# Order and loads of the K and Q projections at the start of an eight-core layer

### Which function is being tuned?

```python
q = xn @ Wq.T + bq;  k = xn @ Wk.T + bk;  v = xn @ Wv.T + bv
q = q * t + rotate_every_two(q) * t        # t: sine/cosine table
k = k * t + rotate_every_two(k) * t
attn = softmax(q @ k.T / sqrt(512)) @ v
h = qlinear(layernorm(xn) * gamma + beta, w1, b1)   # ternary weights, 8-bit activations
ffn = qlinear(gelu(h), w2, b2)
out = x + attn + ffn
```

### What was edited?

K of blocks 0 and 1 precedes Q of block 0, so the order on TensorE becomes K0 K1 Q0 K2 Q2 K3 K4 Q4 K5 K6 Q6 K7. `xnT` is assigned so that block 0 keeps its buffer for Q0. In block 0 each tile gets its own square root, scale and shift as soon as its statistics stand; the other blocks have one for four tiles. The first table is loaded only when all transposes of block 0 have landed, and Wq only when the last x tile of block 1 is in, with the table of block 1 between its pieces. The tables of blocks 1, 3 and 5 have a second place, `tabx`, in the part of `xn` that block 7 fills; ScalarE's normalisation of block 7 waits until K5 is evicted. VectorE's statistics are placed anew between the evictions.

```diff
@@ -45,9 +45,22 @@
     return (8 * (t // 4) + t % 4) * 128
 
 
-def group0(b):
-
-    return 8 * b + 8 * ((b + 1) // 2)
+
+
+K_FIRST = tuple(8 * u for u in (0, 1, 3, 5, 6, 8, 9, 11))
+Q_FIRST = {0: 16, 2: 32, 4: 56, 6: 80}
+
+XNT_FREE = (0, 0, 16, 24, 40, 48, 64, 72)
+
+
+def xnT_of(b):
+
+    return b if b < 2 else (b + 1) % 2
+
+
+def xnT_use(b):
+
+    return sum(xnT_of(a) == xnT_of(b) for a in range(b + 1))
 
 
 def chunk(i):
@@ -55,7 +68,7 @@
     return i // 2 + 4 * (i % 2)
 
 
-NG = group0(NB)
+NG = 96
 RING = (0, 1, 2, 3, 6, 7)
 
 
@@ -116,6 +129,7 @@
...
         tabs = [at(f"tabs{i}", 192 + 2 * i, [128, 512], F32) for i in range(4)]
+        tabx = [at(f"tabx{i}", 120 + 2 * i, [128, 512], F32) for i in range(4)]
...
@@ -159,6 +173,7 @@
         wq_in, wv_in = sem("wq_in"), sem("wv_in")
         x_in = [sem(f"x_in{i}") for i in range(4)]
         tab_in = [sem(f"tab_in{i}") for i in range(4)]
+        tabx_in = [sem(f"tabx_in{i}") for i in range(4)]
         ve_set, sd_set, nm_set, xn_set = (sem(n) for n in ("ve_set", "sd_set", "nm_set", "xn_set"))
         u2_set, sd2_set = sem("u2_set"), sem("sd2_set")
         xnT_in = [sem(f"xnT_in{i}") for i in range(2)]
@@ -197,13 +212,13 @@
                     sp.dma_start(out=x_r[i][:], in_=d["x_perm"][i * 128:(i + 1) * 128, :]
                                  ).then_inc(x_in[i], 16)
                 for b in range(NB):
-                    if b >= 2:
-                        sp.wait_ge(kq_done, group0(b - 1))
                     for i in range(4):
                         g = 4 * b + i
                         sp.wait_ge(xn_set, g + 1)
-                        sp.dma_start_transpose(out=xnT[b % 2][:, :, i * 128:(i + 1) * 128],
-                                               in_=xn[:, g, :]).then_inc(xnT_in[b % 2], 16)
+                        if i == 0 and b >= 2:
+                            sp.wait_ge(kq_done, XNT_FREE[b])
+                        sp.dma_start_transpose(out=xnT[xnT_of(b)][:, :, i * 128:(i + 1) * 128],
+                                               in_=xn[:, g, :]).then_inc(xnT_in[xnT_of(b)], 16)
                         if b + 1 < NB:
                             sp.dma_start(out=x_r[i][:],
                                          in_=d["x_perm"][(g + 4) * 128:(g + 5) * 128, :]
@@ -282,30 +297,40 @@
             def _(pool):
 
                 def load_tab(b, j):
-                    pool.dma_start(out=tabs[j][:], in_=d["tab"][j * 128:(j + 1) * 128,
-                                                                b * 512:(b + 1) * 512]
-                                   ).then_inc(tab_in[j], 16)
+                    src = d["tab"][j * 128:(j + 1) * 128, b * 512:(b + 1) * 512]
+                    if b in (1, 3, 5):
+                        pool.dma_start(out=tabx[j][:], in_=src).then_inc(tabx_in[j], 16)
+                    else:
+                        pool.dma_start(out=tabs[j][:], in_=src).then_inc(tab_in[j], 16)
 
                 for dj in range(8):
                     pool.dma_start(out=wk[:, dj, :], in_=d["wkT"][dj * 128:(dj + 1) * 128, :]
                                    ).then_inc(wk_in[dj], 16)
+
+                pool.wait_ge(xnT_in[0], 64)
                 for j in range(4):
                     load_tab(0, j)
+                pool.wait_ge(x_in[3], 32)
                 for dj in range(8):
                     pool.dma_start(out=wq[:, dj, :], in_=d["wqT"][dj * 128:(dj + 1) * 128, :]
                                    ).then_inc(wq_in, 16)
-                for b in range(NB):
-                    n = group0(b)
+                    if dj % 2:
+                        load_tab(1, dj // 2)
+                for j in range(4):
+                    pool.wait_ge(kq_out, K_FIRST[1] + 2 * j + 2)
+                    load_tab(3, j)
+                for b in (0, 2, 4, 6):
                     for j in range(4):
-                        if b % 2 == 0:
-                            n_q = n + 8 + 2 * j
-                            for i in (2 * j, 2 * j + 1):
-                                pool.wait_ge(kq_out, n + 8 + i + 1)
-                                pool.dma_start(out=qT_d[chunk(i), :, b * 256:(b + 2) * 256],
-                                               in_=qo[i % 4][:]).then_inc(qo_out[i % 4], 16)
-                        if b + 1 < NB:
-                            pool.wait_ge(kq_out, n + (8 if b % 2 == 0 else 0) + 2 * j + 2)
-                            load_tab(b + 1, j)
+                        for i in (2 * j, 2 * j + 1):
+                            pool.wait_ge(kq_out, Q_FIRST[b] + i + 1)
+                            pool.dma_start(out=qT_d[chunk(i), :, b * 256:(b + 2) * 256],
+                                           in_=qo[i % 4][:]).then_inc(qo_out[i % 4], 16)
+
+                        load_tab((2, 4, 6, 7)[b // 2], j)
+                    if b == 2:
+                        for j in range(4):
+                            pool.wait_ge(kq_out, K_FIRST[3] + 2 * j + 2)
+                            load_tab(5, j)
                 pool.wait_ge(kq_done, NG)
                 for dj in range(8):
                     pool.dma_start(out=wv[:, dj, :], in_=d["wvT"][dj * 128:(dj + 1) * 128, :]
@@ -389,38 +414,33 @@
                     if n >= 8:
                         pe.wait_ge(kq_out, n - 7)
 
-                for b in range(NB):
-                    n = group0(b)
-                    pe.wait_ge(xnT_in[b % 2], 64 * (b // 2 + 1))
-                    if b == 0:
+                def project(first, w, b):
+                    for i in range(8):
+                        e = chunk(i)
+                        free_bank(first + i)
                         for dj in range(8):
-                            pe.wait_ge(wk_in[dj], 16)
-                            for i in range(8):
-                                e = chunk(i)
-                                mm = pe.matmul(ps[i][:], wk[:, dj, e * 128:(e + 1) * 128],
-                                               xnT[0][:, dj, :], start=(dj == 0), stop=(dj == 7))
-                                if dj == 7:
-                                    mm.then_inc(kq_done, 1)
-                    else:
-                        for i in range(8):
-                            e = chunk(i)
-                            free_bank(n + i)
-                            for dj in range(8):
-                                mm = pe.matmul(ps[(n + i) % 8][:], wk[:, dj, e * 128:(e + 1) * 128],
-                                               xnT[b % 2][:, dj, :],
-                                               start=(dj == 0), stop=(dj == 7))
+                            mm = pe.matmul(ps[(first + i) % 8][:], w[:, dj, e * 128:(e + 1) * 128],
+                                           xnT[xnT_of(b)][:, dj, :],
+                                           start=(dj == 0), stop=(dj == 7))
+                        mm.then_inc(kq_done, 1)
+
+                pe.wait_ge(xnT_in[0], 64)
+                for dj in range(8):
+                    pe.wait_ge(wk_in[dj], 16)
+                    for i in range(8):
+                        e = chunk(i)
+                        mm = pe.matmul(ps[i][:], wk[:, dj, e * 128:(e + 1) * 128],
+                                       xnT[0][:, dj, :], start=(dj == 0), stop=(dj == 7))
+                        if dj == 7:
                             mm.then_inc(kq_done, 1)
-                    if b % 2 == 0:
-                        if b == 0:
-                            pe.wait_ge(wq_in, 128)
-                        for i in range(8):
-                            e = chunk(i)
-                            free_bank(n + 8 + i)
-                            for dj in range(8):
-                                mm = pe.matmul(ps[(n + i) % 8][:], wq[:, dj, e * 128:(e + 1) * 128],
-                                               xnT[0][:, dj, :],
-                                               start=(dj == 0), stop=(dj == 7))
-                            mm.then_inc(kq_done, 1)
+                for b in range(1, NB):
+                    pe.wait_ge(xnT_in[xnT_of(b)], 64 * xnT_use(b))
+                    project(K_FIRST[b], wk, b)
+                    if b == 1:
+                        pe.wait_ge(wq_in, 128)
+                        project(Q_FIRST[0], wq, 0)
+                    elif b % 2 == 0:
+                        project(Q_FIRST[b], wq, b)
 
 
                 def scores(t):
@@ -537,31 +557,36 @@
                     after(dve.bn_stats(c(bst, 12 * i + 6, 6), x_r[i][:, 512:1024]))
                     dve.bn_aggr(c(mv, 2 * g, 2), c(bst, 12 * i, 12))
 
-                def var_eps(b):
-                    v = mv[:, 8 * b:8 * b + 8].rearrange("p (g k) -> p g k", k=2)
-                    after(dve.tensor_copy(c(nm, 4 * b, 4), v[:, :, 0]))
-                    dve.tensor_scalar(out=c(ve, 4 * b, 4), in0=v[:, :, 1], scalar1=EPS,
+                def norm(g, n, step):
+
+                    v = mv[:, 2 * g:2 * (g + n)].rearrange("p (g k) -> p g k", k=2)
+                    dve.drain()
```

(122 more changed lines are left out.)

### What did one profiled run look like?

The page is one execution under the profiler, slowest core; times in us unless marked ns, Lnnn a source line. Parts: engine busy times, 40 slices in busy tenths (PEclk is TensorE's granted clock), DMA queues, the critical chain, the costliest instruction groups (busy, mean ns, idle before and its releaser), DMA issues.

```text
span 1361.0 us, 16032 instructions; the slowest of 8 cores (1340.3 to 1361.0 us)
## 1 busy us (share of the span) xinstructions
PE 1141.6 (84%) x5122; PEld 506.1 (37%) x5122; DVE 731.1 (54%) x1309; ACT 363.9 (27%) x524; POOL 223.1 (16%) x354
## 2 busy tenths in 40 slices
PE   0589889889999988698897951879999999999995
PEld 0234334334444433243443420334444444444442
DVE  1376564222222214665665650757788887788852
ACT  1112111254544442011111110232243322343330
POOL 3022021111111111222222220201111111211101
PEclk9999889999999998798999985989999999999997
DMA  9866964778999987588898887644456434565322
GB/s 189 210 188 156 215 186 109 132 185 193 244 213 208 227 216 184 164 211 222 223 226 210 221 214 244 202 85 86 106 120 113 89 85 93 117 113 105 86 55 62
DMA packets 275138, 221.28 MB, mean 163 GB/s; under 512 B 226288, under 2 KB 234480, under 8 KB 274928
## 3 DMA queue, kind: packets, MB, share of 16 engines
q1 hardware_dynamic: 228608, 88.11, 32.8%
q0 software_dynamic: 36544, 121.66, 32.7%
q10 hardware_dynamic: 9904, 10.50, 2.7%
HBM read 146.81 MB, written 29.36 MB: 129 GB/s over the span
## 4 chain that ended last, share of the span: by engine, by line
DMA 34%; PE 28%; DVE 17%; issue 9%; ACT 4%; SPq 4%; ACTq 3%; POOL 1%; DVEq 1%; POOLq 0%
PE ps L495 13%; DMA wch<-w1T 11%; DMA wch<-w2T 10%; PE ps L409 5%; PE ps L420 4%; DMA pT<-probs 4%; DMA xqT<-xq 3%; DVE wq L659 3%; SPq L205 2%; PE ps L511 2%; ACTq L855 2%; DMA ovT<-ov 2%; DMA xnT<-xn 2%; DVE m L655 2%; ACT wch L826 2%
## 5 line engine op out<-in xcount | busy, mean ns | idle before, releaser
L435 PE MATMUL ps<-kT,qT 128*128 128x512 bf16 x1024 | 234.7, 390 | 48.3 <-DVE ssb L626 48.3
L495 PE MATMUL ps<-w1q,xqT 128*128 128x512 fp8e4 x1024 | 223.6, 379 | 13.0 <-DMA xqT<-xq 13.0
L511 PE MATMUL ps<-w2q,hqT 128*128 128x512 fp8e4 x1024 | 226.4, 382 | 6.8 <-DMA hqT<-hq 6.8
L460 PE MATMUL ps<-xn,pT 128*128 128x512 bf16 x1024 | 223.6, 379 | 0.0
L435 PEld LDWEIGHTS ps<-kT,qT 128*128 128x128 bf16 x1024 | 101.7, 100 | 178.9 <-issue 66.4
L875 ACT ACTIVATE h<-h 128x512 f32<-128x512 f32 x128 | 80.5, 630 | 262.3 <-DVE h L727 260.9
L495 PEld LDWEIGHTS ps<-w1q,xqT 128*128 128x128 bf16 x1024 | 99.1, 98 | 137.2 <-issue 19.7
L511 PEld LDWEIGHTS ps<-w2q,hqT 128*128 128x128 bf16 x1024 | 100.7, 98 | 130.1 <-issue 11.1
L460 PEld LDWEIGHTS ps<-xn,pT 128*128 128x128 bf16 x1024 | 100.2, 98 | 120.8
L820 ACT ACTIVATE probs<-ssb,nmx 128x1024 bf16<-128x1024 f32 x64 | 73.1, 1142 | 264.8 <-DVE nmx L633 190.5
L409 PE MATMUL ps<-xnT,wk 128*128 128x512 bf16 x448 | 105.8, 400 | 19.7 <-DMA xnT<-xn 19.7
(11 more groups left out here) (82 smaller groups left out, 764.2 us busy)
## 6 DMA issues: line engine op xcount, KB each, us to landing
wch<-w1T POOLq DMA_DIRECT2D x64, 512.0 KB, 5.2
wch<-w2T POOLq DMA_DIRECT2D x64, 512.0 KB, 5.3
x_r<-x_perm SPq DMA_DIRECT2D x32, 512.0 KB, 5.8
tabs<-tab POOLq DMA_DIRECT2D x32, 256.0 KB, 4.0
xres<-x_perm SPq DMA_DIRECT2D x16, 512.0 KB, 5.9
partial<-xres SPq DMA_DIRECT2D x16, 512.0 KB, 8.1
z<-x_perm POOLq DMA_DIRECT2D x16, 512.0 KB, 5.1
part<-partial POOLq DMA_DIRECT2D x16, 512.0 KB, 5.5
```

Of the source, the lines that this page charges most:

```text
L435: mm = pe.matmul(ps[n % 4][:], qT[t % 2][:, e, :], kT[:, e, j * 512:(j + 1) * 512], start=(e == 0), stop=(e == 7))
L460: mm = pe.matmul(ps[4 + i][:], pT[t % 2][:, k, :], xn[:, k, i * 512:(i + 1) * 512], start=(k == 0), stop=(k == 31))
L495: mm = pe.matmul(ps[RING[n % 6]][:], xqT[t % 2][:, dj, :], w1q[:, dj, hc * 512:(hc + 1) * 512], start=(dj == 0), stop=(dj == 7))
L511: mm = pe.matmul(ps[4 + i][:], hqT[t % 2][:, k, :], w2q[:, k, i * 512:(i + 1) * 512], start=(k == 0), stop=(k == 31))
```

### How long did it take before?

| | |
|---|---|
| time, median of 3 | 1387.05 us (1360.28 to 1501.93) |
| profiled execution, its own time | 1362.56 us |
| span of its slowest core | 1361.0 us (cores 1340.3 to 1361.0) |
| PE busy | 1141.6 us (84%) |
| DVE busy | 731.1 us (54%) |
| ACT busy | 363.9 us (27%) |
| projection of K and Q on PE | 49.25 us to about 245 us of the span |
| chain that ended last | DMA 34%, PE 28%, DVE 17%, issue 9% |

### Faster or slower?

Change in run time: +1.7%.

The kernel after takes 1.017 times the kernel before, with a 95% interval of 1.0107 to 1.0234: some 23 us slower. Its profiled execution took 1384.18 us against 1362.56 us. The medians (1398.22 and 1373.66 us) contain disturbed executions, which the ratio leaves out.

A forecast was written before the change was run, and what follows sets the result against it. Up to 245 us, TensorE's twelve K and Q passes and four idle places set the time. 10 us won at K of block 2 minus 5 for a new gap made 5 off the profiled 1362.6: 1357 us, range 1335 to 1378.

The forecast's parts named there:

- start of the first pass: Block 0: first transposes' stall ends near 20 us, first pass starts near 31 instead of 49.25; 18 us won.
- the second stall: Block 1's transposes: Wq and second table loads start just then and stall them similarly; 8 us go back.
- the new gap: Before K of block 7: its statistics move to K of block 6, one Q pass to hide the chain; some 5 us lost.
- K of block 1 starts near 55: K pass of block 1: starts near 55 us and not at 47 because its transposes stall; 8 us go back.
- The start at 47: K pass of block 1: the assumed start, in us, without the stall of block 1's transposes.
- strongest counter-case: Wq burst holds block 1's transposes until drained; K of block 1 starts past 65 us, about 1368 us with the new gap.
- K of block 2 starts near 55 + 14 + 20.5: K pass of block 2: follows its statistics, ending with K of block 1; starts at 89.5 instead of 99.31, 10 us won.
- The chain of 19.3 us: Block 2, from first of its last statistics to landing: 19.3 us, 6.92 of it transfer, over one 13.98 us pass.
- the gaps before blocks 4 and 6 keep their order of work and stay: Idle time before K of blocks 4 and 6, twice about 6.60 us before the change, claimed unchanged.

### Why was the prediction wrong, and where it was right?

**The outcome and its main cause.** The change was forecast to win 5 us and makes the kernel slower by a factor of 1.017 (1.0107 to 1.0234). The cause is the new order with its placement of statistics, not the held-back loads: it leaves the transposes of block 1 only K0 to hide in, and puts those of blocks 2 and 7 under passes that store. No run separates order from placement, but for block 7. With only the order and placement changed the kernel took 1.0217 times the time before, and the attention stage began 26.9 us later (273.5 against 246.6 us, mean of the cores). With only the loads held back and block 0 normalised by tiles it took 0.9942 times the time before, and attention began 9.3 us earlier. Together they cost 25.1 us, 7.5 more than the two halves added, since the new order also exposes what the held-back loads do to block 1.

The forecast was a sum; by its terms (change of each stretch in us, mean of the cores):

| term | forecast | measured |
|---|---|---|
| start of the first pass | -18 | -17.1 |
| K0 to the next pass, the second stall | +8 | +17.7 |
| K1, Q0 to K2 | 0 | +9.8 |
| K2 to K6 | 0 | +7.5 |
| K6 to the scores, the new gap | +5 | +7.2 |
| sum | -5 | +25.1 |

**Why the order costs.** A K pass stores nothing in HBM; a Q pass stores its eight groups. Before the change K1 hid the transposes of block 2, block 1's had both K0 and Q0 to land in, and block 7's had K6 and Q6. Now Q0 hides the transposes of block 2 and Q6 those of block 7, each together with its own stores, table loads and, for block 2, the x loads of the next block. From block 2's last statistics to the landing of its last transpose it took 28.0 us instead of 19.3, over the same 14 us of cover. With the stores cut to 8 of 128 partitions, attention began 10.7 us earlier in the new order and only 1.6 us earlier in the old, and of the 7.5 us by which the idle time before K2 had grown 5.4 went. So the stores' bytes explain most of that gap, but only about 9 of the 25.1 us in all. With small stores in both kernels the change still loses 16.0 us: the second stall takes back the early start, and the stretches from K1 on are 14.5 us longer. Of these 14.5 us only the gap before K7 was traced further, to the place of block 7's statistics. The Trainium skill, on its page "DMA: Bandwidth & Descriptors", section "Issuing engines are not separate DMA queues", says that transfers started by different engines run on the same 16 DMA engines and interleave. The trace agrees: the transfers to and from the Q array, nearly all of them GpSimd's stores, took 6.0 us to land in the median instead of 2.3, and block 2's last transpose, issued by SyncE beside them, took 14.18 us instead of 6.92.

**Right: the first pass.** The forecast was a start near 31 us, by a stall of the transposes that ends near 20 us. With the table and Wq held back and tiles normalised singly, the stall ended at 21.5 us and the first pass started at 32.8 us in the mean, 17.1 us won.

**Wrong in size: "K of block 1 starts near 55".** It started at 66.4 us. The forecast took a stall similar to the first, and it was: 14.26 us, where the stall in block 0 of the kernel before had been 13.22. The step that failed is its price, 8 us on a start at 47. The Wq and table loads were issued while block 1 was being transposed, as was forecast, but the transposes then waited as long as ever. With Wq issued after block 1's transposes, K1 started at 53.0 us and the whole kernel took 1.0079 times the time before. So the burst itself cost some 13.4 us. The start at 47 was early too: in the run with Wq later the first pass began at 33.2 us, took 16.4 us, and K1 then waited another 3.5 us in the mean, on the slowest core for its last transpose. In all 17.7 us went back where 8 had been forecast, and the early start was lost entirely. In the old order the same burst costs 6.3 us, since Q0 lies between: the stretch from K0 to the next pass was 22.2 us against 15.9. The prediction had named this as its strongest counter-case, with K1 past 65 us and 1368 us in all; the time was 1384, because the next errors came on top.

**Wrong: "K of block 2 starts near 55 + 14 + 20.5".** The chain of 19.3 us was measured under a K pass and carried over to a Q pass. It took 28.0 us there, and K1 with Q0 took 44.4 us to K2 instead of 34.6. This is the largest error of mechanism, 9.8 us: 7.5 us of it are idle time before K2 (14.4 us, before 6.9), and 2.3 us the slow pass that K1 now is, behind its own wait (16.1 us, before 13.8). The 19.3 us was read rightly; the transfers that would run beside the chain were not asked for.

**Wrong: "the gaps before blocks 4 and 6 keep their order of work and stay".** The stretches from K2 to K4 and from K4 to K6 grew by 5.5 and 2.0 us. The 5.5 us are idle time: 1.8 us before K3, where there had been none, and 10.8 instead of 7.2 us before K4. Block 3 is now normalised late in K2, so its transposes run under Q2 with Q2's stores. The stretches also grew with the loads as before (4.7 and 3.6 us), so they belong to the order; with small stores they still stood 5.2 and 1.6 us over the kernel before with small stores. What makes up those 5.2 us is not settled, and no run moved block 3's statistics back.

**Nearly right: the new gap before K7.** Forecast 5 us, measured 7.2 us for the stretch from K6 to the scores. With block 7's statistics put back under K5 that stretch fell to 42.2 us (before 43.9), and attention began 6.7 us earlier than in the kernel after; the whole time of that run (1.0146, interval 1.008 to 1.0213) does not separate from 1.017.

**The clock.** A slow pass follows each long wait: 16.52 us for K1 and 15.93 us for K2, against 13.98. TensorE's granted clock was 0.53 of full over 98 to 108 us, while it idled, and 1.00 again over 117 to 127 us. Behind the first pass the slowest core has five such passes (K1, K2, K4, K6, K7) where there were three (K2, K4, K6), and the terms above include them. The Trainium skill, on its page "TensorE: Matmul & The Clock Gate", section "Wait — 56ns, not 53.3ns?", gives 215.7 ns from one matmul of 512 columns to the next at 2.4 GHz. An estimate from that figure is 13.8 us for 64 of them, and the traces agree: two passes without a wait started at 235.56 and 249.38 us, 13.82 us apart (13.98 us with the end of the last matmul).

### What carries over to other kernels?

When work is reordered so that another pass hides a transfer chain, take the chain's length from a stretch in which the same other transfers run, or add them: 14 us of cover by a pass that stores is not 14 us of cover by one that does not. A bulk load that is held back does not vanish; it lands on whatever transfers run when it is let go, so look there for the pass that can hide it. Here holding it back moved the end of the projections 9.3 us forward in the order that had such a pass and 1.8 us in the one that lacked it. Held back further in that order, until the transposes that it had stalled were in, it won another 15.0 us.

### What did the runs show of the hardware that was not expected?

A transpose issued behind a burst of weight loads can hold the issuing queue itself. One instruction took 8.05 us (kernel after, block 0, behind Wk), 13.22 us (kernel before, block 0), 14.26 us (kernel after, block 1, behind Wq) and 11.04 us (kernel before with the loads held back, block 1), where others took 1.2 us, so the x loads queued behind it start late as well. Each time it was the second transpose of its block. Full DMA engines alone do not do it: with Wq let go only after block 1's transposes, the DMA share was 1.07 over 39 to 53 us, and each of the four took 1.5 to 3.0 us to issue. Why the burst does is not shown.

A transfer made 16 times smaller lands only somewhat sooner in such traffic. From 85 to 112 us in the new order the 128 KB stores took 8.3 us to land in the median and the stores cut to 8 KB 5.6 us, by the DMA view of the two runs (first the kernel after, then with small stores; KB each, median us to landing). In the old order the small ones took 1.7 us in the median over 50 to 260 us.

```profile
qT_sp<-qo POOLq DMA_DIRECT2D x8, 128.0 KB, 8.3
```

```profile
qT_sp<-qo POOLq DMA_DIRECT2D x8, 8.0 KB, 5.6
xnT<-xn SPq DMA_TRANSPOSE x4, 8.0
```
